# An audio tower kernel: full-height convolution operands, filler matmuls and row-interleaved stack transfers in its first part

### What does this kernel compute?

```python
for i in range(9):                                  # L = 375, B = 16, 4 channels
    d = 2 ** i
    h = relu(conv1d(x, conv_w[i], padding=2 * d, dilation=d) + conv_b[i])   # 3 taps
    scale = bn_gamma[i] * rsqrt(bn_var[i] + 1e-5)
    h = h * scale + (bn_beta[i] - bn_mean[i] * scale)
    x = x + h[:, :, :L]
h = transpose(conv1d(x, out_w) + out_b)             # (16, 375, 64)

n = layernorm(h); g = layernorm(n) * ln_gamma + ln_beta
q, k, v = heads(g @ W_qkv.T)                        # 8 heads of 32
a = einsum('bhij,bhid->bhjd', softmax(q @ k.T / sqrt(32)), v)
a = a * sigmoid(heads(n @ W_gate.T + b_gate))
h = h + n + merge(a) @ W_final.T + b_final

z = layernorm(h)
e = (sigmoid(z @ proj_w.T + proj_b) > 0.5)          # 8 experts on or off
h = h + (sign(z) @ sign(sum_over_e(e * weight))) * scale
```

### Which lines change?

The convolution operands become 128 rows high: `cw` and `xa` grow to 128 partitions, the added rows of `cw` are zero and those of `xa` one, and each convolution matmul contracts over 128 rows. Filler matmuls are run before the first block (5), after each block (8, 1, 1, 1, 2, 1, 1, 1, 2), after the first transposes (3) and after the first signal's k (4); the 14 fillers ahead of the first scores become 4. `stack_rows` puts row d of part r on partition 4d + r of `stack` and no longer on 32r + d; all eight transfers stay on SP. The scale and shift of the norms inside the blocks are computed for block 0 first, mostly on DVE, and block 0's shifted input is made by DVE. Some loads go from ACT's to SP's queue, two preparations on DVE move by a block, and the last squares go from ACT to POOL.

```diff
-OPEN = 0
-FILL = (0,) * BLOCKS
+OPEN = 5
+FILL = (8, 1, 1, 1, 2, 1, 1, 1, 2)
-WARM = 14
+WARM = 4
-        cw = sb("cw", [BC, BLOCKS * TAPS, BC])
+        cw = sb("cw", [128, BLOCKS * TAPS, BC])
-        xa = [sb(f"xa{i}", [BC + 1, N]) for i in range(2)]
+        xa = [sb(f"xa{i}", [128, N]) for i in range(2)]
+        def stack_rows(eng, dst, r, i):
+            part = 2 * i + (r % 2 if i else r // 2)
+            eng.dma_start(dst[r:128:4, i].rearrange("p h g n -> p h (g n)"),
+                          qk[:, part].rearrange("p g n -> p (g n)")).then_inc(stacked, 16)
...
@@ block.sync
-            sp.dma_start(cp[:], conv_p).then_inc(ld_conv, 16)
-            sp.dma_start(cw[:, TAPS:], conv_w[:, TAPS:]).then_inc(ld_conv_rest, 16)
+            sp.dma_start(cp[:], conv_p).then_inc(ld_cp, 16)
+            sp.dma_start(cw[0:BC, TAPS:], conv_w[:, TAPS:]).then_inc(ld_conv_rest, 16)
...
+            for r in range(2):
+                sp.dma_start(w32[C * r:C * r + C, :], w_in).then_inc(ld_win, 16)
+            for dst, src in ((lng, ln_g), (lnb, ln_b)):
+                sp.dma_start(dst[:], src).then_inc(ld_b, 16)
...
                         for r in range(4):
-                            part = 2 * i + (r % 2 if i else r // 2)
-                            sp.dma_start(stack[1 - par][D * r:D * r + D, i].rearrange("p h g n -> p h (g n)"),
-                                         qk[:, part].rearrange("p g n -> p (g n)")).then_inc(stacked, 16)
+                            stack_rows(sp, stack[1 - par], r, i)
@@ block.tensor
-            pe.wait_ge(ld_conv, 32)
+            pe.wait_ge(ld_conv, 16)
             pe.wait_ge(ld_x, 16)
+            pe.wait_ge(ones_set, 2)
+            pe.wait_ge(cw_set, 1)
...
-                                       cw[:, n * TAPS + k, :], cur[0:BC, lo - sh:hi - sh],
+                                       cw[:, n * TAPS + k, :], cur[:, lo - sh:hi - sh],
...
                     mm.then_inc(work_full, 1)
+                    if at(s, -2):
+                        keep_busy(3)
...
                         todo[name]()
+                        if at(s, -1) and name == QK[-1]:
+                            keep_busy(WARM)
@@ block.scalar
-            for r in range(2):
-                act.dma_start(w32[C * r:C * r + C, :], w_in).then_inc(ld_win, 16)
-            for dst, src in ((lng, ln_g), (lnb, ln_b)):
-                act.dma_start(dst[:], src).then_inc(ld_b, 16)
...
-                        if name == QK[-1] and at(s, -1):
-                            square_last()
@@ block.vector
-                dve.memset(xa[i][BC:BC + 1, :], 1.0).then_inc(ones_set, 1)
+                dve.memset(xa[i][BC:128, :], 1.0).then_inc(ones_set, 1)
...
+            dve.wait_ge(ld_cp, 16)
+            dve.tensor_scalar(bn_s[:], cp[0:BC, 4, :], EPS, None, ALU.add).then_inc(bn_ready, 1)
+            def shifts(lo, hi, power, k):
+                dve.wait_ge(bn_power, power)
+                dve.tensor_tensor(bn_s[:, lo:hi], bn_t[:, lo:hi], cp[0:BC, 1, lo:hi], ALU.mult).then_inc(bn_ready, 1)
+                dve.wait_ge(bn_ready, k + 1)
+                dve.tensor_tensor(bn_t[:, lo:hi], bn_s[:, lo:hi], cp[0:BC, 3, lo:hi], ALU.mult).then_inc(bn_ready, 1)
+                dve.wait_ge(bn_ready, k + 2)
+                dve.tensor_tensor(bn_t[:, lo:hi], cp[0:BC, 2, lo:hi], bn_t[:, lo:hi], ALU.subtract).then_inc(bn_ready, 1)
+                dve.wait_ge(bn_ready, k + 3)
+            shifts(0, 1, 1, 1)
+            dve.wait_ge(ld_x, 16)
+            dve.tensor_scalar(xt[:], xa[0][0:BC, :], bn_t[:, 0:1], None, ALU.add).then_inc(shifted, 1)
...
+                if n == 0:
+                    shifts(1, BLOCKS, 2, 4)
@@ block.gpsimd
-            pool.wait_ge(ld_conv, 32)
-            pool.tensor_scalar(bn_s[:], cp[0:BC, 4, :], EPS, None, ALU.add).then_inc(bn_ready, 1)
-            pool.wait_ge(bn_ready, 1)
-            pool.tensor_tensor(bn_t[:], bn_s[:], half[0:BC, 0:BLOCKS], ALU.pow).then_inc(bn_ready, 1)
...
-            for n in range(BLOCKS):
+            pool.memset(cw[BC:128, 0:TAPS], 0.0).then_inc(cw_set, 1)
+            pool.wait_ge(cw_set, 1)
+            pool.memset(cw[BC:128, TAPS:], 0.0).then_inc(cw_set, 1)
+            pool.wait_ge(cw_set, 2)
+            for lo, hi in ((0, 1), (1, BLOCKS)):
+                pool.wait_ge(bn_ready, 1)
+                pool.tensor_tensor(bn_t[:, lo:hi], bn_s[:, lo:hi], half[0:BC, lo:hi], ALU.pow).then_inc(bn_power, 1)
+            pool.wait_ge(bn_ready, 7)
+            for n in range(1, BLOCKS):
                 geq(pool, x_ready, n)
                 pool.tensor_scalar(xt[:], xa[n % 2][0:BC, :], bn_t[:, n:n + 1], None, ALU.add).then_inc(shifted, 1)
...
-            for i in range(3):
-                deviations(*LATE[i], 3 + i)
+            deviations(*LATE[0], 3)
+            square_late(2)
+            deviations(*LATE[1], 4)
+            deviations(*LATE[2], 5)
```

More of the change, by code:

```diff
@@ L238, in build @@
         ones_set = sem("ones_set")
-        bn_ready = sem("bn_ready")
+        bn_ready, bn_power, cw_set, ld_cp = sem("bn_ready"), sem("bn_power"), sem("cw_set"), sem("ld_cp")
         conv_done = sem("conv_done")
@@ L379, in _ @@
             sp.dma_start(ow[:], out_w).then_inc(ld_ow, 16)
+            for r in range(2):
+                sp.dma_start(w32[C * r:C * r + C, :], w_in).then_inc(ld_win, 16)
+            for dst, src in ((lng, ln_g), (lnb, ln_b)):
+                sp.dma_start(dst[:], src).then_inc(ld_b, 16)
             sp.dma_start(fb[:, :, 0:C], fin_b).then_inc(ld_b, 16)
+            sp.dma_start(wf[:], w_fin).then_inc(ld_w, 16)
+            sp.dma_start(gb[:], gate_b).then_inc(ld_w, 16)
             for r in range(2):
                 sp.dma_start(pw32[C * r:C * r + C, :], proj_w).then_inc(ld_w, 16)
-            sp.dma_start(wf[:], w_fin).then_inc(ld_w, 16)
-            sp.dma_start(gb[:], gate_b).then_inc(ld_w, 16)
             for dst, src in ((ident, c_ident), (sums, c_sum), (power, c_power), (pb, proj_b)):
@@ L441, in _ @@
                     pe.wait_ge(ld_conv_rest, 16)
+                    pe.wait_ge(cw_set, 2)
                 cur = xa[n % 2]
@@ L467, in _ @@
             pe.wait_ge(x_ready, BLOCKS)
-            pe.wait_ge(ones_set, 4)
             pe.wait_ge(ow_ready, 4)
@@ L479, in _ @@
                         pe.wait_ge(h_copied_a, 1)
-                    pe.matmul(part_bank(i, t), xa[BLOCKS % 2][:, t:N:TT], owc[:, lo:hi, :].rearrange("k b c -> k (b c)"),
+                    pe.matmul(part_bank(i, t), xa[BLOCKS % 2][0:BC + 1, t:N:TT], owc[:, lo:hi, :].rearrange("k b c -> k (b c)"),
                               start=True, stop=True).then_inc(h_done, 1)
@@ L636, in table_sign @@
                                ACT.Sign).then_inc(sg_ready, 1)
-            act.dma_start(cw[:, 0:TAPS], conv_w[:, 0:TAPS]).then_inc(ld_conv, 16)
+            act.dma_start(cw[0:BC, 0:TAPS], conv_w[:, 0:TAPS]).then_inc(ld_conv, 16)
             act.wait_ge(consts_set, 1)
             act.activation(q3[0:1, 0, 0:1], half[0:1, 0:1], ACT.Relu)
-            for r in range(2):
-                act.dma_start(w32[C * r:C * r + C, :], w_in).then_inc(ld_win, 16)
-            for dst, src in ((lng, ln_g), (lnb, ln_b)):
-                act.dma_start(dst[:], src).then_inc(ld_b, 16)
-            act.wait_ge(ld_conv, 32)
+            act.wait_ge(ld_cp, 16)
             for n in range(BLOCKS):
@@ L673, in _ @@
                     act.activation(cen[:, lo:hi, t, :], part_tile(i, t), ACT.Copy).then_inc(h_copied_a, 1)
[L675 to L679, removed]
             def step(s, par, st, ring):
@@ L775, in _ @@
             dve.memset(add[:], 0.0).then_inc(ones_set, 1)
-            dve.wait_ge(ld_conv, 32)
+            dve.wait_ge(ld_cp, 16)
[11 more added lines that the diff above has]
+            dve.tensor_scalar(xt[:], xa[0][0:BC, :], bn_t[:, 0:1], None, ALU.add).then_inc(shifted, 1)
             for n in range(BLOCKS):
@@ L788, in _ @@
                 q3i = 3 * INNER
-                if n == 1:
+                if n == 0:
+                    shifts(1, BLOCKS, 2, 4)
+                if n == 2:
                     dve.wait_ge(ld_ow, 16)
                     dve.tensor_reduce(owm[:, :, 0], ow[:], AX.X, ALU.add).then_inc(ow_ready, 1)
-                if n == 2:
+                if n == 3:
                     dve.wait_ge(ow_ready, 1)
@@ L798, in _ @@
                     dve.tensor_scalar(gbh[:], gb[:], 0.5, None, ALU.mult).then_inc(w_ready, 1)
-                if n == 3:
+                if n == 4:
                     dve.wait_ge(ow_ready, 2)
@@ L802, in _ @@
                                       ALU.subtract).then_inc(ow_ready, 2)
-                if n == 4:
+                if n == 5:
+                    dve.wait_ge(w_high, 2)
+                    dve.scalar_tensor_tensor(wl[:, 0:q3i], w32[:, 0:q3i], lng[:, 0:1], wh[:, 0:q3i], ALU.mult,
+                                             ALU.subtract).then_inc(w_ready, 1)
+                if n == 5:
                     dve.wait_ge(w_ready, 3)
@@ L808, in _ @@
```

(2 more changed lines are left out.)

### Where does the old version spend its time?

How to read it: one execution, slowest core, us unless ns; L and a number is a source line. 1 busy time by engine, 2 the same in 40 slices (tenths; PEclk the granted TensorE clock), 3 DMA queues, 4 the chain that set the end, 5 groups by cost and what they waited for, 6 DMA issues and landing times.

```text
span 443.3 us, 9312 instructions
## 1 busy us (share of the span) xinstructions
PE 387.2 (87%) x3064; PEld 222.7 (50%) x3064; DVE 355.7 (80%) x853; ACT 333.6 (75%) x1046; POOL 268.6 (61%) x438
## 2 busy tenths in 40 slices
PE   1999984689899989999999999999999999987662
PEld 1434432234465645565555564656556565544562
DVE  3344743978899989999999999999999999987530
ACT  1344351799999988999999999999999989887000
POOL 3342458225657867677768676767777645556552
PEclk9999997899999999999999999999999999999556
DMA  7000047677694869595978787878868695941340
GB/s 156 5 1 1 0 59 82 87 147 102 130 190 146 122 169 147 151 147 172 120 190 121 186 141 169 148 157 168 147 176 128 164 146 164 133 151 55 101 150 9
DMA packets 29866, 54.71 MB, mean 123 GB/s; under 512 B 4361, under 2 KB 23129, under 8 KB 29818
## 3 DMA queue, kind: packets, MB, share of 16 engines
q1 hardware_dynamic: 22378, 28.38, 43.4%
q0 software_dynamic: 6912, 25.17, 17.7%
q10 hardware_dynamic: 528, 0.58, 0.6%
HBM read 26.95 MB, written 2.58 MB: 67 GB/s over the span
## 4 chain that ended last, share of the span: by engine, by line
POOL 43%; issue 23%; PE 17%; ACT 6%; DVE 5%; DMA 4%; SPq 1%; POOLq 1%; DVEq 0%
POOL entry L1048 8%; POOL vn L1023 6%; ACT probs L749 4%; PE scores L425 4%; PE scores L451 4%; POOL z L1036 3%; POOL st L1030 3%; POOL zsp L364 2%; DMA stack<-qk 2%; POOL yo L1068 2%; POOL yo L1066 2%; POOL zsg L1038 2%; PE scores L480 2%; POOL x L1032 2%; POOL cen L366 2%
## 5 line engine op out<-in xcount | busy, mean ns | idle before, releaser
L749 ACT ACTIVATE probs<-scores,mx 125x375 f32<-125x375 f32 x384 | 220.0, 588 | 32.0 <-DVE mx L936 29.9
L936 DVE TENSOR_REDUCE mx<-scores 125x1 f32<-125x375 f32 x384 | 189.0, 535 | 19.9 <-PE scores L601 18.5
L601 PE MATMUL scores<-stack 128*125 128x375 f16 x384 | 118.6, 349 | 15.8 <-ACT probs L749 8.1
L1023 POOL TENSOR_TENSOR vn<-vv,ri 125x128 f32<-125x128 f32 x96 | 38.2, 398 | 98.0 <-DVE ri L922 97.9
L601 PEld LDWEIGHTS scores<-stack 128*125 128x125 f16 x384 | 47.9, 137 | 76.0 <-ACT probs L749 51.1
L749 ACT ACTIVATION_READ_ACCUMULATOR probs<-scores,mx 125x1 f32 x384 | 84.2, 219 | 0.0
L904 DVE TENSOR_TENSOR entry<-entry,sgn 125x1024 f16<-125x1024 f16 x96 | 77.0, 819 | 5.8 <-DMA entry<-sign_table,idx 5.8
L583 PE MATMUL attend<-probs,vn 125*32 125x375 f32 x768 | 78.0, 494 | 2.0 <-POOL vn L1023 1.9
L564 PE MATMUL work<-ident,entry 125*128 125x125 f16 x768 | 62.2, 229 | 7.2 <-DVE entry L904 7.1
L564 PEld LDWEIGHTS work<-ident,entry 125*128 125x128 f16 x768 | 53.1, 105 | 14.4 <-DVE entry L904 10.5
L1048 POOL DMA_INDIRECT entry<-sign_table,idx x48 | 47.5, 990 | 18.0 <-issue 14.6
(11 more groups left out here) (137 smaller groups left out, 627.3 us busy)
## 6 DMA issues: line engine op xcount, KB each, us to landing
stack<-qk SPq DMA_DIRECT2D x128, 187.5 KB, 6.3
out<-yo SPq DMA_DIRECT2D x16, 93.8 KB
sign_table<-table SPq DMA_DIRECT2D x1, 1024.0 KB, 8.4
entry<-sign_table,idx POOLq DMA_INDIRECT x48, 5.7
w<-in_w_in ACTq DMA_DIRECT2D x2, 256.0 KB, 5.2
cw<-in_conv_w SPq DMA_DIRECT2D x1, 384.0 KB, 6.6
ow<-in_out_w SPq DMA_DIRECT2D x1, 260.0 KB
bits<-in_c_bits SPq DMA_DIRECT2D x1, 128.0 KB
```

The costliest lines, as they stand in the source:

```text
L601: pe.matmul(scores[0:TP, i // 2, i % 2, 0:N], slots[:, 0, i, hg, TP * t:TP * t + TP], slots[:, 1, i, hg, :], start=True, stop=True).then_i ...
L749: act.activation(probs[:, g % SLOTS, i, :], scores[0:TP, h % 2, i % 2, 0:N], ACT.Exp, scale=-1.0, bias=mx[:, g % SLOTS, i:i + 1], accum_ou ...
L936: dve.tensor_reduce(mx[:, k // 4 % SLOTS, k % 4:k % 4 + 1], scores[0:TP, k // 2 % 2, k % 2, 0:N], AX.X, ALU.min).then_inc(max_ready, 1)
L1023: pool.tensor_tensor(vn[:, g % SLOTS], vv[which][:, t, 128 * hg:128 * hg + 128].rearrange("p (h d) -> p h d", d=D), ri[:, g % SLOTS, :].un ...
```

### How long did it take before?

| what | value |
|---|---|
| median of 3 runs | 446.3 us (444.66 to 446.93) |
| profiled execution, time and span | 445.09 us, 443.3 us |
| busy PE, DVE, ACT, POOL | 387.2, 355.7, 333.6, 268.6 us |
| addition that ends a block (DVE, L785) | 601 ns, x9 |
| relu of a block (DVE L780, ACT L649) | 405 and 413 ns, x9 |
| shifted input of a block (POOL, L990) | 1436 ns, x9 |
| exponentials (ACT, L749), with their sums' reads | 588 + 219 ns, x384 |
| maxima (DVE, L936) | 535 ns, x384 |

### What was expected?

PE at the low 1.2 GHz clock was taken to bound the convolutions and projection before a loop bound by ACT and DVE. Savings of 12, 2, 4, 1, 3 and 1 us made 23 us: 423 us, between 414 and 435 us.

### Did it help?

| | before | changed |
|---|---|---|
| median, lowest to highest | 446.6 us, 444.66 to 446.93 (4 runs) | 420.2 us, 418.02 to 421.95 (4 runs) |
| profiled execution, time and span | 445.09, 443.3 us | 421.95, 420.1 us |

What follows compares the result with a forecast made beforehand.

Steps and rivals of the forecast that it cites:

- PE bounds the convolutions, at the low clock, and full-height operands with fillers raise it early: Before the steady loop, 11.21 to 57.11 us: PE bounds at 1.2 GHz; taller operands and 128-row fillers should raise the clock early.
- Blocks 1 to 8 give 12 us: Blocks 1 to 8, 32.2 us at 4.0 us each: 2.4 to 2.6 us per block at 2.4 GHz, 12 us less.
- The projection gives 4 us at the high clock: Projection stage, 43.44 to 57.11 us: up to 6 us possible, counted as 4 us for 65-row matmuls, few fillers and DVE close behind.
- Block 0's shorter path gives 2 us: Block 0, with DVE making its input and POOL's pow on one column: 2 us less.
- Spreading the stack's rows gives 3 us at the last landing: First signal's last stack transfer, landing 9.18 us after issue: rows spread over all partitions should give 3 us.
- Faster q and k give 1 us: The q and k stage after the projection: 1 us less.
- Scores that start at the high clock give 1 us: First scores, started at the high clock: 1 us less.
- The loop stays: Steady loop, bound by ACT and DVE: no change.
- The way in which it would have been slower, the clock staying low despite the fillers,: Before the loop: about 20 fillers add 8 us on PE, transfer and block 0 return 5 us, 449 us; slower given 0.03.

### Why was the prediction right in its sum and wrong in most of its terms?

The forecast was 423 us, 414 to 435 us; measured were 420.2 us, 26.4 us less than before. The main causes are two, of similar size. First, TensorE's clock in the convolutions: with the convolutions put back to 64 rows and the 23 fillers around them left out, the kernel took 431.2 us, 11.0 us more, and blocks 1 to 8 took 32.2 us, as before the change, and not 23.4 us. Second, the placement of the stack's rows over all partitions: put back alone it cost 9.5 us (429.7 us), and put alone into the kernel before it saved 9.2 us (437.2 us). (By the spans of the single profiled executions the three figures are 9.6, 7.4 and 5.9 us.) The remaining 6 us are mostly the shorter way to block 1, 4.1 us in the traces.

- **"PE bounds the convolutions, at the low clock, and full-height operands with fillers raise it early": held.** The six convolution matmuls of a block went from 2.13 to 1.17 us at about 5 us into the kernel. Each part alone failed: 128 rows without the fillers never raised it in the blocks (432.65 us, one execution), and fillers with 64 rows raised it and lost it before block 3 (437.15 us, one execution; each filler was then a cost). The Trainium skill, in "TensorE: Matmul & The Clock Gate", section "Part 1: The HAM clock gate (the "warmup" mystery)", has low as the default and activity as what releases it; by that rule the fillers at the start help, and the traces agree: with them block 1's convolution took 1.17 us, without them 2.14 us. Being busy was not sufficient: before the change 46 us of gapless matmuls over 8 to 65 rows ran at the low level.
- **"Blocks 1 to 8 give 12 us": over-sized, 8.9 us.** I took 2.4 to 2.6 us for a block from the loop of convolution, relu and addition. A plain block took 2.48 us, but it was PE that set it (1.1 us of convolution, 1.05 us of table, 0.3 us of filler). At 25 us the clock fell, so blocks 7 and 8 together gained nothing (7.1 us before and after): block 7 gained 1.0 us, and the fillers after block 8 cost as much at the low level. Block 1 lost 0.66 us more to the load of the experts' weights, a wait that the forecast did not have.
- **"The projection gives 4 us at the high clock": failed, 0.3 us.** The clock was at half from 25 to 45 us. The forecast had taken 2 us off a possible 6 for the projection's own 65 rows; but the clock was low before the projection began. With a projection over 128 rows and eight more fillers the clock held and the stage took 7.8 us instead of 13.4 us, yet the kernel took 421.35 us. There q waited 3.12 us for DVE, which had the second signal's norm ahead of it, with two operations stretched by 2.5 us; the clock fell again later, at about 60 us. How much of the loss that fall made was not separated.
- **"Block 0's shorter path gives 2 us": under-sized, 4.1 us.** The block's parameters landed 2.3 us after issue instead of 4.5 us, and the chain from them to the first output got shorter: the scale and shift for one block, mostly on DVE, and the shifted input in 0.41 us on DVE instead of 1.25 us on POOL. In the kernel with the convolutions put back, block 1 began as early, and its chain of waits starts with the landing of the input at 3.56 us, where the kernel before had waited for the parameters until 5.88 us. So 2.3 of the 4.1 us lie ahead of block 0, a part that the forecast had left out, and 1.8 us in the shorter chain. No run shows which of the moved loads gave the earlier landing.
- **"Spreading the stack's rows gives 3 us at the last landing": under-sized, 6.9 us.** The last transfer landed 2.3 us after its issue instead of 9.2 us, because the transfers no longer queue: the queue's packets took 20.6% of the DMA engines' time in 420.1 us (86.5 us) instead of 43.4% in 443.3 us (192 us). From 62 to 66 us, with the first signal's transfers under way, the kernel before moved 145 GB/s at a DMA share of 0.98, and the same kernel with only the new placement 291 GB/s at 0.82. The eight issues on SP, 0.65 us apart, now bound them, and no backlog is left to land. The Trainium skill, in "SBUF — State Buffer", section "Door 1: The DMA port swizzle (why `[64,N]` ≈ `[32,N]`)", says that partitions 0 to 31, or 64 to 127, reach only 8 of 16 ports, and by its map every fourth partition up to 127 reaches all 16. An estimate by that rule: the packets' time would halve. The traces have it at 0.45 (86.5 of 192 us), which agrees. No run tried a third placement, so the placement is shown to be the cause, and the ports as its reason are not shown.
- **"Faster q and k give 1 us": over-sized, 0.4 us.** SP's eight issues follow each other at 0.65 us, whatever PE does.
- **"Scores that start at the high clock give 1 us": held in size, not by the start alone.** From the first scores to the first output projection it was 1.0 us less. The first four scores took 0.85 us instead of 1.51 us, and the first piece of the table on DVE came 0.6 us sooner after them. With the new placement alone the scores started high too (0.80 us), but the clock was low again later (0.52 from 80 to 85 us) and the stretch took 28.1 us, against 27.9 us before and 26.9 us in the changed kernel.
- **"The loop stays": held within what can be told.** The rest of the span is 1.7 us shorter in the one trace of the changed kernel (338.8 us against 340.4 us). The kernel with only the new placement had none of it (340.9 us), so no gain of the loop from faster transfers is shown, although over the whole kernel the scores' waits for them fell from 20.9 to 3.3 us; their waits for ACT rose from 59.2 to 63.7 us.
- **The way in which it would have been slower, the clock staying low despite the fillers,** did not come about. The run with fillers and 64 rows shows that this was a real danger: there the clock fell, and the fillers were a cost.

The sum was right by luck, because errors of opposite sign met: 3 us too much for the blocks and 4 us too much for the projection, against 2 us too little at the start, 4 us at the transfers and 2 us in the loop, by the traces; the medians lie 3 us further apart than the two traces' spans do, and that is not assigned to a stage.

### What carries over to other kernels?

Read TensorE's clock from the length of a known matmul in every stage, also where PE is busy without a gap: a stage of low matmuls can run at half speed all through, and zero rows in the operands together with full-height fillers raised it here for 20 us, where the rows alone never raised it and the fillers alone lost it within two blocks. When one transfer after another lands late although few bytes move, look at which partitions they write; rows dealt out over all 128 partitions cost no instruction here and saved 9 us. Before speeding up a stage, see which engine's work stands right behind it in program order: the 5.6 us that a projection over 128 rows saved on PE came to 3.3 us at the first scores and to nothing in the median.

### What did the runs show of the hardware that I had not expected?

- The clock fell though PE had been idle for only 0.10 us of the last 15 us, at 25 us in the profiled execution of the changed kernel and at 30.8 us in a kernel that differed only in the placement of the stack's rows; the second reached the copy of the first transposed signal 3.7 us earlier. A gain that rests on the clock can differ by that much between two executions.
- The granted clock of a window reads 1.00 until the first change is recorded, though PE runs at the low level: with the convolutions put back the window 10 to 15 us reads 1.00 while a block's convolution takes 2.14 us, and in the kernel with 64 rows and fillers it takes 2.13 us where the window reads 0.50. The length of the matmuls decides.
- Two DVE operations that take 0.35 us each elsewhere took 1.29 and 1.93 us while POOL squared from 36.5 to 39.5 us. The Trainium skill, in "SBUF — State Buffer", section "Who interferes with whom", says that of a DVE operation with two inputs in SBUF and a GpSimd operation that reads SBUF the later waits for the earlier. Both DVE operations have two such inputs, and the trace agrees: the second ends at 39.7 us, just behind the squares.
